# Projection and expert matmuls of a vision tower in column tiles of 32 tokens

## The chip, the cores and the metric

The kernel runs on one core of a Trainium2 chip. The metric is the device time of one execution in microseconds (us). A core has engines that run side by side: TensorE (PE; its weight loads are listed apart as PEld), VectorE (DVE), ScalarE (ACT), GpSimd (POOL) and SyncE (SP), which here issues all transfers..

## What is computed

Eight images are cut into 4x4 patches, embedded in 128 channels, and pass one transformer block: attention with 8 heads of 16 channels over 3138 tokens (3136 patches and two class tokens) and a feed-forward layer that picks one of 16 experts per image.

```python
h = tok(x)                      # 8 images x 3138 tokens x 128
h = h + attn(layernorm(h))      # 8 heads of 16, rotary, softmax, then out @ Wproj.T + bproj
z = layernorm(h)
scores = softmax(mean(z, axis=1) @ Wg + bg)
idx = argmax(scores)
h = h + gate * (z @ We[idx] + be[idx])
```

All of it is in float32. The change concerns two products, `out @ Wproj.T` (the projection) and `z @ We[idx]` (the expert).

## The kernel before, in words

**The loop.** A loop over the 8 images, unrolled over the 8 heads, does attention. The scores of a head are a strip-wise row of 50 strips (25 tiles of 128 keys, each for two halves of 1570 queries), cut into 78 units of 1008 columns. For each unit TensorE computes the scores into one of three PSUM slots (`qk`, L1119, two row tiles of the array, 128 keys wide), ScalarE exponentiates it into a ring of six units (L652), and TensorE multiplies strips of it by the values (`pv`, L1142): four column tiles of 32 output partitions each, j = 0 to 3, which take 393 or 391 query columns each.

**The order on TensorE** is written out by hand in groups of three units, 26 groups per head: the scores of the next group's three units, then at most one part of other work (`background`), then one or two strips of values. `qk` waits until ScalarE has read the unit that held its slot (`probs`); `pv` waits for the exponentials of its strip.

**The other work** belongs to other images. While image b is attended, image b+1 is embedded and turned into queries, keys and values (`before_piece`), and image b-1 is finished (`after_piece`): its projection, routing, gate and expert. Tables (`A_AT`, `C_AT`) say in which head and group each part stands. The project and expert pieces are 7 each, of four tiles of 128 tokens (the last has one, of 66 tokens), and a part is one tile: 25 project and 25 expert parts per image, in heads 3 to 7. With image 0 there is no earlier image; the last image is finished behind the loop, with nothing beside it. A project or expert part is one matmul: 128 tokens are the stationary operand, the weights the moving one, the output 128 tokens by 128 channels in a quarter of a PSUM bank (L1063 and L1066):

```python
last = nc.tensor.matmul(bank[0:r, at:at + C], NUM[:, t * P:t * P + r], WP[:],
                        start=True, stop=True)
```

Each float32 matmul shows in the trace as two weight loads and two passes. When a piece's last part is done, `c_issued` tells VectorE, which adds the four tiles to the residual (L879) and takes statistics (L696), or scales and adds the expert's (L902). PSUM bank `PO[0]` or `PO[1]` is used for it, whichever the values leave free in that half of the head.

In the profile the project parts' stationary operand and the numerator `NUM` have the name XN, whose memory it is.

Of the kernel before, what the change touches and what calls it, by code (L numbers as in the profile page):

```python
# [21 lines left out]
C = 128  # L22
# [4 lines left out]
P = 128  # L27
# [65 lines left out]
def parts_of(kind, g):  # L93
    return {"rows": 1, "query": 2, "key": 2, "route": 1, "gate": 1}.get(kind, GROUPS[g][1])
# [87 lines left out]
def rows_of(t):  # L182
    return LAST if t == NT - 1 else P


def vit_tower(nc, io, out):
# [20 lines left out]
    with ctx:  # L207
        def sb(name, shape, dt=F32):
            return ctx.enter_context(nc.sbuf_tensor(name, shape, dt))
# [13 lines left out]
        WP = sb("WP", [C, C])  # L223
# [18 lines left out]
        NUM = XN[:, :, :].rearrange("p t c -> p (t c)")[:, 0:N]  # L242
        XNT = sb("XNT", [C, SPAN])
# [30 lines left out]
        WS = sb("WS", [C, C])  # L274
# [733 lines left out]
        def _(pe):  # L1008
            def tiles(kind, g, part):

                return range(4 * g + part, 4 * g + part + 1)
# [35 lines left out]
            def after_piece(turn, i, bank, part):  # L1047
                kind, g = C_PIECES[i]
                if kind == "route":
                    pe.wait_ge(routed, 4 * turn + 1)  # L1050
                    last = nc.tensor.matmul(bank[0:1, 0:EXPERTS], mean[:], WG[:], start=True, stop=True)
                elif kind == "gate":
                    pe.wait_ge(routed, 4 * turn + 4)
                    pe.wait_ge(expert_in, 32 * turn + 32)
                    nc.tensor.matmul(bank[:, 0:1], ones[:], gate[:], start=True, stop=True)
                    last = nc.tensor.matmul(bank[:, 4:4 + C], ones[:], BS[:], start=True, stop=True)
                else:
                    if part == 0 and kind == "project" and g == 0:
                        pe.wait_ge(attn_ready, turn + 1)
                    for t in tiles(kind, g, part):  # L1060
                        r, at = rows_of(t), (t % 4) * C
                        if kind == "project":
                            last = nc.tensor.matmul(bank[0:r, at:at + C], NUM[:, t * P:t * P + r], WP[:],  # L1063
                                                    start=True, stop=True)
                        else:
                            last = nc.tensor.matmul(bank[0:r, at:at + C], XNT[:, t * P:t * P + r], WS[:],  # L1066
                                                    start=True, stop=True)
                if part == parts_of(kind, g) - 1:
                    last.then_inc(c_issued, 1)
# [54 lines left out]
            def pv(b, h, k):  # L1124
# [10 lines left out]
                for j in range(4):  # L1135
# [3 lines left out]
                    for c0, c1 in spans:  # L1139
# [13 lines left out]
                             stop=True).then_inc(bound_step, 1)  # L1153
# [4 lines left out]
            for i in range(NA):  # L1158
                if i == 2:
# [3 lines left out]
                                     start=True, stop=True).then_inc(folded, 1)  # L1163
# [15 lines left out]
            with pe.Fori(0, B) as b:  # L1179
                for h in range(HEADS):  # L1180
                    a_at, c_at = A_AT.get(h, {}), C_AT.get(h, {})

                    def background(i):

                        bank = bank_of(i)
                        if i in c_at:
                            piece, part = c_at[i]
                            with pe.If(b > 0):
                                if part == 0:

                                    pe.wait_ge(o_out[bank], HEADS * b + h + 1 - bank + 1)
                                    if piece:
                                        pe.wait_ge(c_drained, NCP * b + piece)
                                after_piece(b, piece, PO[bank], part)
                        if i in a_at:
                            piece, part = a_at[i]
                            with pe.If(b < B - 1):
                                if part == 0:

                                    pe.wait_ge(o_out[bank], HEADS * b + h + 1 - bank + 1)  # L1200
                                    if piece:
                                        pe.wait_ge(a_drained, NA * following(b) + piece)
                                    if pieces_in(c_at, bank):
                                        pe.wait_ge(c_drained, NCP * b + pieces_in(c_at, bank)[-1] + 1)
                                before_piece(following(b), piece, PO[bank], part)
# [33 lines left out]
            for i in range(NCP):  # L1239
                if i == NG:  # L1240
                    for g in range(NG):
                        turn(g, S[g % 2][:, 0, :])
                pe.wait_ge(c_drained, NCP * B + max(i - 1, 0))
                for part in range(parts_of(*C_PIECES[i])):
                    after_piece(B, i, PO[i % 2], part)
# [55 lines left out]
```

## Time and profile before

| | |
|---|---|
| median of 3 runs | 4945.57 us (4943.84 to 4946.53) |
| the profiled execution | 4943.42 us |
| its span in the profile | 4941.6 us |
| granted TensorE clock, mean | 0.988 |
| TensorE matmuls busy | 4631.2 us (94%) |
| ScalarE busy | 4604.9 us (93%) |
| VectorE busy | 1203.5 us (24%) |

Busy time is the time in which at least one instruction of the engine runs; instructions of TensorE and ScalarE overlap, so a mean duration times a count is more than it. The granted clock is a share of the full 2.4 GHz. A row of a group of instructions gives line, engine, operation, output and inputs, then count, busy us and mean ns, then the idle time of the engine ahead of them and what ended it. A released wait names who ended it.

### The profile page before, as it was taken

Reading aid. Unit: us, or ns where it says so; the run is one execution under the profiler, and the core shown is the slowest. Engines: PE = TensorE matmul, PEld = TensorE weight load, DVE = VectorE, ACT = ScalarE, POOL = GpSimd, SP = SyncE. Lnnn points to the kernel's source line nnn. Section 1 sums busy time; section 2 is a strip of 40 time slices with the busy share of each in tenths; the row PEclk is TensorE's granted clock in tenths of the full one; section 3 lists DMA queues with packets and bytes.
Section 4 is the critical chain, followed back from the end, with each engine's and each line's share of the span. In section 5 each row is a group of like instructions: output and inputs, shape, how many; then the busy total and the mean of one; then the engine's idle time right before and its main releaser. Section 6 shows DMA issues by size and latency. Waiting matters only on the chain.

```text
span 4941.6 us, 119277 instructions
## 1 busy us (share of the span) xinstructions
PE 4631.2 (94%) x42394; PEld 2320.3 (47%) x42394; DVE 1203.5 (24%) x2773; ACT 4604.9 (93%) x5018; POOL 64.4 (1%) x76
## 2 busy tenths in 40 slices
PE   4899999999999999999999999999999999999994
PEld 3444444554445444444444544445444554444442
DVE  6103101333012420135011440124301333000304
ACT  0899999999999999999999999999999999999992
POOL 0000000000000000000000000000000000000000
PEclk9999999999999999999999999999999999999996
DMA  4323322432334431442323432352332541333212
GB/s 139 69 66 86 66 43 56 103 93 44 63 67 100 89 55 42 94 102 57 69 50 102 90 64 48 66 106 76 61 63 49 117 87 36 58 58 75 37 30 69
DMA packets 133910, 351.64 MB, mean 71 GB/s; under 512 B 22157, under 2 KB 94496, under 8 KB 119584
## 3 DMA queue, kind: packets, MB, share of 16 engines
q1 hardware_dynamic: 133328, 343.66, 33.5%
q8 instruction: 392, 6.42, 0.6%
q14 instruction: 190, 1.56, 0.1%
HBM read 224.79 MB, written 118.78 MB: 70 GB/s over the span
## 4 chain that ended last, share of the span: by engine, by line
PE 69%; ACT 20%; issue 6%; DVE 3%; DMA 1%; ACTq 1%; SPq 0%; DVEq 0%
PE PO L1142 33%; PE S L1119 29%; ACT E L652 20%; PE PO L1063 2%; PE PO L1043 1%; PE PO L1066 1%; PE PO L1033 1%; PE PO L1036 1%; ACTq L650 0%; ACTq L645 0%; DVE QB L774 0%; DVE PARTS L789 0%; DVE QB L784 0%; DVE QSH L783 0%; DMA XNT<-rows_scratch 0%
## 5 line engine op out<-in xcount | busy, mean ns | idle before, releaser
L652 ACT ACTIVATE E<-S 128x1008 f32<-128x1008 f32 x4992 | 4598.5, 1040 | 232.6 <-PE S L1119 208.2
L1142 PE MATMUL PO<-E,VX 128*32 128x393 f32 (+4 forms) x27136 | 2476.8, 482 | 10.4 <-issue 6.6
L1119 PE MATMUL S<-QA,KA 50*128 50x504 f32 (+30 forms) x13120 | 1993.4, 392 | 161.3 <-ACT E L652 84.0
L1119 PEld LDWEIGHTS S<-QA,KA 50*128 50x128 f32 x13120 | 1206.7, 183 | 1397.2 <-ACT E L652 1205.3
L1142 PEld LDWEIGHTS PO<-E,VX 128*32 128x32 f32 x27136 | 799.2, 109 | 980.4 <-issue 497.5
L909 DVE COPY OB<-PO 128x393 f32<-128x393 f32 x128 | 72.5, 567 | 1081.8 <-PE PO L1142 1079.0
L1043 PE MATMUL PO<-XNT,WQK 51*128 51x224 f32 x448 | 138.1, 398 | 30.5 <-DVE QB L774 30.1
L738 DVE COPY H<-PO 128x512 f32<-128x512 f32 (+1 forms) x56 | 35.5, 634 | 523.8 <-PE PO L1033 523.3
L760 DVE TENSOR_TENSOR VRES<-PO,BV 128x512 f32<-128x512 f32 (+1 forms) x56 | 35.4, 634 | 494.0 <-PE PO L1036 494.0
L902 DVE SCALAR_TENSOR_TENSOR VRES<-PO,gcol,VRES 128x512 f32<-128x512 f32 (+1 forms) x56 | 38.6, 693 | 463.5 <-PE PO L1066 463.2
L774 DVE TENSOR_SCALAR QB<-PO,BQK 128x448 f32<-128x448 f32 (+1 forms) x112 | 76.6, 684 | 306.9 <-PE PO L1043 303.3
L879 DVE TENSOR_TENSOR VRES<-PO,H 128x512 f32<-128x512 f32 (+1 forms) x56 | 35.4, 633 | 426.1 <-PE PO L1063 425.9
L1063 PE MATMUL PO<-WP,XN 128*128 128x128 f32 (+1 forms) x400 | 94.0, 329 | 36.2 <-DVE XN L867 34.1
L627 POOL COPY VX<-VH 128x400 f32<-128x400 f32 x64 | 55.2, 862 | 4643.1 <-DMA VH<-v_scratch 3695.2
L806 DVE STREAM_TRANSPOSE XNT<-XN 32x800 f32<-32x800 f32 x112 | 112.3, 1003 | 2.5
L1043 PEld LDWEIGHTS PO<-XNT,WQK 51*128 51x128 f32 x448 | 80.9, 203 | 46.8 <-DVE QB L774 36.9
L1066 PE MATMUL PO<-WS,XNT 128*128 128x128 f32 (+1 forms) x400 | 93.3, 326 | 1.3 <-DVE VRES L902 1.3
L1063 PEld LDWEIGHTS PO<-WP,XN 128*128 128x128 f32 (+1 forms) x400 | 59.7, 195 | 73.8 <-issue 68.0
L1036 PE MATMUL PO<-WV,XNT 51*128 51x128 f32 (+1 forms) x400 | 80.2, 294 | 14.4 <-DVE XNT L797 14.4
L1033 PE MATMUL PO<-WE,DX 51*128 51x128 f32 (+1 forms) x400 | 79.6, 293 | 0.0
L1036 PEld LDWEIGHTS PO<-WV,XNT 51*128 51x128 f32 (+1 forms) x400 | 69.7, 201 | 18.9 <-issue 14.7
L1066 PEld LDWEIGHTS PO<-WS,XNT 128*128 128x128 f32 (+1 forms) x400 | 58.7, 191 | 35.1 <-issue 24.7
(97 smaller groups left out, 938.0 us busy)
## 6 DMA issues: line engine op xcount, KB each, us to landing
QA<-qk_scratch SPq DMA_DIRECT2D x384, 196.1 KB
KA<-qk_scratch SPq DMA_DIRECT2D x384, 196.1 KB
qk_scratch<-PARTS SPq DMA_DIRECT2D x96, 448.0 KB, 3.3
o_scratch<-OB SPq DMA_DIRECT2D x128, 196.5 KB, 2.0
v_scratch<-VRES SPq DMA_DIRECT2D x32, 400.0 KB, 2.6
VH<-v_scratch SPq DMA_DIRECT2D x64, 200.0 KB, 2.9
DX<-r_scratch SPq DMA_DIRECT2D x48, 196.5 KB
XN<-o_scratch SPq DMA_DIRECT2D x48, 196.5 KB
```

The lines of the kernel that those rows point to most:

```text
L627: nc.gpsimd.tensor_copy(VX[par][:, :, 0:HD], VH[par][:]).then_inc(v_staged, 1)
L652: nc.scalar.activation(E[:, at:at + UW].rearrange("p (n w) -> p n w", w=BW), S[u % SLOTS][:, :, 0:BW], ACT.Exp, scale=SCALE).then_inc(prob ...
L774: nc.vector.tensor_scalar(QB[:, 0:w], bank[:, 0:w], BQK[:, side:side + 1], None, ALU.add).then_inc(a_drained, 1)
L806: last = nc.vector.transpose(XNT[32 * j:32 * j + 32, :].rearrange("p (t c) -> p t c", c=P)[:, :, 32 * i:32 * i + 32], XN[32 * i:32 * i + 3 ...
L909: nc.vector.tensor_copy(OB[:], PO[half][:, 0:JW]).then_inc(o_out[half], 1)
L1033: last = nc.tensor.matmul(bank[0:r, at:at + C], XS[:, t * P:t * P + r], WE[:], start=True, stop=True)
L1036: last = nc.tensor.matmul(bank[0:r, at:at + C], XR[:, t * P:t * P + r], WV[0:FK, :], start=True, stop=True)
L1043: last = nc.tensor.matmul(bank[:, x:y], WQK[0:FK, side, :], XR[:, s + x:s + y], start=True, stop=True)
L1063: last = nc.tensor.matmul(bank[0:r, at:at + C], NUM[:, t * P:t * P + r], WP[:], start=True, stop=True)
L1066: last = nc.tensor.matmul(bank[0:r, at:at + C], XNT[:, t * P:t * P + r], WS[:], start=True, stop=True)
L1119: last = nc.tensor.matmul(S[u % SLOTS][0:r, n, at:at + w], KA[par][rows_, kt * P:kt * P + r].bitcast(F32R), QA[par][rows_, q0:q0 + w].bitc ...
L1142: last = nc.tensor.matmul(PO[half][32 * j:32 * j + 32, to:to + c1 - c0], VX[par][0:r, kt, :], E[0:r, c0 % EW:c0 % EW + c1 - c0], start=kt ...
```

## The change

The one matmul of a part becomes four, of 32 tokens each, whose outputs lie at partitions 0, 32, 64 and 96 of the same quarter of the bank: tile by tile in the array's four column tiles. The moving operand is the same 128 columns of weights in each. The tile of 66 tokens becomes 32, 32 and 2. The signal stays on the last matmul of a piece.

```diff
                     for t in tiles(kind, g, part):
                         r, at = rows_of(t), (t % 4) * C
-                        if kind == "project":
-                            last = nc.tensor.matmul(bank[0:r, at:at + C], NUM[:, t * P:t * P + r], WP[:],
-                                                    start=True, stop=True)
-                        else:
-                            last = nc.tensor.matmul(bank[0:r, at:at + C], XNT[:, t * P:t * P + r], WS[:],
+                        src, w = (NUM, WP) if kind == "project" else (XNT, WS)
+
+                        for y in range(0, r, 32):
+                            m = min(32, r - y)
+                            last = nc.tensor.matmul(bank[y:y + m, at:at + C], src[:, t * P + y:t * P + y + m], w[:],
                                                     start=True, stop=True)
```

On TensorE, at a project part of the loop (head 3), the instructions from the scores (L1119) to the wait ahead of the values (L1129) stand so:

```order
 L1119 MATMUL S<-QA,KA 128x504 x2
 L1188 COMPARE_AND_BRANCH
-L1063 MATMUL PO<-WP,XN 128x128
+L1066 MATMUL PO<-WP,XN 32x128 x4
 L1188 UNCONDITIONAL_BRANCH
 L1129 REGISTER_ALU
```

One matmul of 128 output partitions became four of 32 in its place; what stands ahead and behind is as it was.

On TensorE, behind the loop, where the last image is finished (L1078 are transposes of the normalised rows, L1055 and L1056 the gate):

```order
-L1063 MATMUL PO<-WP,XN 128x128 x24
-L1063 MATMUL PO<-WP,XN 66x128
+L1066 MATMUL PO<-WP,XN 32x128 x98
+L1066 MATMUL PO<-WP,XN 2x128
 L1078 MATMUL S<-ident,XN 128x128 x24
 L1078 MATMUL S<-ident,XN 128x66
```

Here 25 matmuls became 99, one after the other on the engine; the expert's 25 change in the same way. The other engines' instructions are the same in both kernels.

## Rows read from the trace of the kernel before

**Rows 1.** The page, busy time, share and instructions of each engine:

```profile
PE 4631.2 (94%) x42394; PEld 2320.3 (47%) x42394; DVE 1203.5 (24%) x2773; ACT 4604.9 (93%) x5018; POOL 64.4 (1%) x76
```

**Rows 2.** The page, costliest groups: xcount | busy us, mean ns | idle before, releaser:

```profile
L652 ACT ACTIVATE E<-S 128x1008 f32<-128x1008 f32 x4992 | 4598.5, 1040 | 232.6 <-PE S L1119 208.2
L1142 PE MATMUL PO<-E,VX 128*32 128x393 f32 (+4 forms) x27136 | 2476.8, 482 | 10.4 <-issue 6.6
L1119 PE MATMUL S<-QA,KA 50*128 50x504 f32 (+30 forms) x13120 | 1993.4, 392 | 161.3 <-ACT E L652 84.0
...
L1142 PEld LDWEIGHTS PO<-E,VX 128*32 128x32 f32 x27136 | 799.2, 109 | 980.4 <-issue 497.5
...
L1063 PEld LDWEIGHTS PO<-WP,XN 128*128 128x128 f32 (+1 forms) x400 | 59.7, 195 | 73.8 <-issue 68.0
```

**Rows 3.** Who waited for whom: us in total, times, longest us:

```profile
PEld S L1119 <- ACT E L652: 1205.3, 2486, 3.4
...
DVE VRES L879 <- PE PO L1063: 425.9, 50, 12.5
...
ACT E L652 <- PE S L1119: 208.2, 164, 131.7
```

**Rows 4.** Exponentials in stretches, start:end length, busy (x), clock, DMA share, GB/s:

```profile
363.27:723.55 360.28, 356.27 (x391) 1.00 0.33 64
2124.91:2494.62 369.71, 361.24 (x392) 1.00 0.34 67
621.34:643.11 21.77, 21.77 (x25) 1.00 0.01 2
2388.82:2412.09 23.27, 22.55 (x26) 1.00 0.01 2
4742.20:4765.45 23.25, 22.56 (x25) 1.00 0.01 2
405.83:408.50 2.67, 2.67 (x5) 1.00 0.21 75
2167.48:2170.71 3.23, 2.85 (x5) 1.00 0.35 133
```

**Rows 5.** Timeline, image 3, head 3, a group with a project part: start, length:

```profile
2170.16 0.99 PE L1119 MATMUL S<-QA,KA 50*128 50x286 f32 x8
...
2171.08 0.30 PEld L1063 LDWEIGHTS PO<-WP,XN 128*128 128x128 f32 x2 [0.24 <-issue]
2171.08 0.49 PE L1063 MATMUL PO<-WP,XN 128*128 128x128 f32 x2
2171.50 0.16 PEld L1142 LDWEIGHTS PO<-E,VX 128*32 128x32 f32 x8
2171.50 1.53 PE L1142 MATMUL PO<-E,VX 128*32 128x393 f32 x18
...
2172.96 1.12 PE L1119 MATMUL S<-QA,KA 50*128 50x402 f32 x8
```

**Rows 6.** Timeline, image 0, head 7, a group without a part:

```profile
702.41 1.25 PE L1119 MATMUL S<-QA,KA 50*128 50x504 f32 x8
...
703.59 1.52 PE L1142 MATMUL PO<-E,VX 128*32 128x393 f32 x16
...
705.04 1.33 PE L1119 MATMUL S<-QA,KA 50*128 50x504 f32 x8
```

**Rows 7.** Timeline, image 0, head 7, a group with one strip of values:

```profile
714.48 0.86 PE L1142 MATMUL PO<-E,VX 128*32 128x393 f32 x8
```

**Rows 8.** The chain that ended last, behind the loop: start, length:

```profile
4881.58 5.47 PE PO L1063 x24
4887.08 0.70 DVE VRES L879
4887.80 0.87 DVE STATS L696 x4
4888.67 0.60 DVE VRES L879
...
4928.84 4.07 PE PO L1066 x32
```

## The prediction

> **What bounds the kernel now.** I read the page's busy times first. TensorE and ScalarE stand level, 94% and 93% [rows 1], so shares alone don't say which of them a shorter matmul helps. The costliest groups [rows 2] show the two big streams: one exponential (L652) per unit of scores, 4992 of them, and the score and value matmuls; the projection and expert parts are small groups beside them. The waits [rows 3] then show both directions: weight loads of the scores wait 1205.3 us for ScalarE, in 2486 places, and ScalarE waits 208.2 us for scores, of which 131.7 us is one wait, the start. So in the loop ScalarE mostly sets the pace, and TensorE is late only now and then.
>
> Where it is late is read from stretches [rows 4]. Heads 3 to 7 hold all project and expert parts of a turn. While image 0 is attended there is nothing of an earlier image to project, and these five heads take 360.28 us; while image 3 is attended they take 369.71 us, with the same exponentials. The 9.43 us more are the 50 parts: 0.19 us each. Eight groups of head 6 say the same (21.77 against 23.27 us), and the last image's head 6 too (23.25). A single group of three units takes 2.67 us there while ScalarE is fed, and 3.23 us in the same place once parts run [rows 4]. The granted clock is 1.00, the upper level (2.4 GHz), in all of them, with and without parts.
>
> The timeline shows how a part does that. In a group with one [rows 5] TensorE runs eight score matmuls, then the part (it starts at 2171.08), then the value matmuls (their first weights at 2171.50): the part takes 0.42 us of TensorE, and the next scores begin 2.80 us after the first. In a group without [rows 6] the value matmuls follow the scores directly, 2.63 us from scores to scores, and the scores there run drawn out (1.25 us instead of 0.99 [rows 5]) because they wait for ScalarE: that is TensorE's slack, and a part of 0.42 us overdraws it by 0.19.
>
> **The change, part by part.** *A part in the loop.* Before: two weight loads of 128 columns and two matmul passes, 0.42 us. How much of it is streaming? Four column tiles of the value matmuls stream at once: a group with one strip lasts 0.86 us [rows 7], with two 1.52 us [rows 6], so a strip costs 0.66 us for two passes of 393 columns, 0.84 ns per column and pass. 128 columns in two passes are 0.215 us. The other 0.205 us of the part are its first wide load, which nothing covers, and the joint at which the array goes over from 128 output columns to tiles of 32.
>
> After: four tiles of 32 tokens, each with two narrow loads and two passes of the same 128 columns of weights. If they run side by side as the value tiles do, they stream 0.215 us again. But the joint from the scores to tiles of 32, which every group pays anyway [rows 6], is now passed ahead of the part; the value matmuls follow it as a second strip follows a first, with their loads under the pass before. So a part costs 0.215 instead of 0.42 us: 0.205 us saved. No row shows four tiles that read the same moving columns. The lower end of the part's cost is nothing at all (then the five heads take image 0's time), the upper end all eight matmuls in turn, 8 x 0.1075 = 0.86 us. I take 0.215, because the nearest rows are the value tiles, in the same mode directly behind it.
>
> By a rule of the Trainium skill (TensorEngine Tiling, When to Use Tiling) column tiling is for a stationary operand of at most 64 columns. This one has 128, the array is full either way, and by that rule alone the sum would be no gain. The rows agree as far as streaming goes, 0.215 us before and after; they differ in the 0.205 us beside it.
>
> *Sum over the loop.* 50 parts in each of 7 turns of the loop are 350, and 350 x 0.205 = 72 us of TensorE. Not all of it can come back: ScalarE's pace caps it at 7 x 9.43 = 66 us. And groups differ. In the start times of the exponentials the 50 groups per image lie between 0 and 0.56 us above the same group of image 0 (first pair: 3.23 against 2.67 [rows 4]); where a group has more than 0.205, only 0.205 returns. Cutting each of the 50 at 0.205 leaves 7.7 of the 9.43 us, 54 us over seven turns. The truth lies between 54 and 66, nearer 54, since score slots keep TensorE from working far ahead; I take 57 us.
>
> *The last image.* Its 50 parts run behind the loop, with no scores or values beside them. There TensorE streams wide matmuls back to back, 24 in 5.47 us and 32 in 4.07 [rows 8], loads covered, and VectorE's addition and statistics (0.60 and 0.87 us per four tiles) take over as the bound. Column tiles stream equally long, so I cost this at nothing, with 2 us to either side; VectorE covers it, and without that cover each 0.1 us more per tile would be 5 us.
>
> *What else moves.* Instructions grow by 12 per part, on TensorE alone; no wait, transfer or signal is added, and the signal stays on the last matmul. VectorE is late nowhere: it waits 425.9 us for the projections [rows 3], so parts that end earlier find it ready. ScalarE is next in line: with the parts' lateness gone it sets the pace in most groups.
>
> *Sum.* The profiled execution took 4943.4 us (its span is 4941.6, the rest lies around it): 4943.4 - 57 = 4886.4. The median of the runs, 4945.6, is 2.2 above it, so I forecast **4889 us**, 1.1% less.
>
> **Rivals.**
> *Only the load gets shorter.* If the part keeps a joint of its own before the value matmuls (another bank of PSUM, another moving tensor), what is saved is the load's width alone: 195 against 109 ns [rows 2], 0.086 us. Cut group by group as above that is 28 us over the seven turns: 4918 us. For it: no row parts the 0.205 us into load and joint. Against: the value matmuls change the moving tile and the bank's partitions from tile to tile without a gap.
>
> *The narrow loads are not covered.* Then each part costs its two passes, 0.215, and two narrow loads in the open, 2 x 0.109 [rows 2]: 0.43 us, 0.013 more than today, 350 times 5 us: 4950 us, no change that can be told. Against it: two strips of value matmuls last 1.52 us with all loads under them but the first. For it: under 393 columns a load has 0.33 us to hide, under 128 only 0.11, about its own length. The Trainium skill (TensorE: Matmul & The Clock Gate, Part 3, The mechanism) says that loads overlap matmuls in flight only where their row groups differ, and column tiles share all rows. By that rule this rival would hold; the trace disagrees for the value tiles.
>
> *Slower: instructions don't come fast enough.* A part now issues 16 loads and matmuls where it issued 4. All that the value strips prove as a lasting rate is 32 of them in 1.52 us, 48 ns each. At that rate a part takes 16 x 0.048 = 0.77 us, 0.35 more than now, in the loop 350 x 0.35 = 122 us: 5068 us. The point at which it decides is 0.42 / 16 = 26 ns per instruction. Against it: eight loads of 109 ns each lie within 0.16 us [rows 5], so they start some 7 ns apart, and the four passes of a tile row are not bound by issue but by 393 columns.
>
> **How the numbers follow.** The forecast, with 4880 to 4892 as its own range (66 and 54 us), gets 0.73; the shorter load alone 0.10; uncovered loads 0.07; issue 0.05; 0.05 is left for what I don't see. The range of 8 in 10 has to reach the second case and 2 us of the last image: 4876 to 4920, which leaves out some 0.17. A measurement of this kernel tells about 0.2% (10 us) from no change. Faster by more: 0.73 + 0.10 and 0.02 of the rest, 0.85; within: 0.07 + 0.01, 0.08; slower: 0.05 + 0.02, 0.07.
>
> **What would show it.** In the changed profile the distance from a part's first load to the first value load is 0.21 to 0.24 us, where it was 0.42; the five heads of an image after the first take 361 to 362 us; ScalarE's wait for scores falls, and TensorE's waits for ScalarE in groups with a part come back; the chain behind the loop stays within 2 us. Wrong would be: 0.33 us between them (the joint stays), 0.42 or more (loads in the open, or issue, which would show as matmuls of one pass over 25 ns apart), or a part of 0.21 us while the five heads stay at 369 (then something other than the parts made TensorE late).

## The result, and the profile after

The changed kernel takes 4914.1 us (median of 6 runs, 4910.8 to 4920.1) against 4944.8 us: the ratio is 0.9938, with a 95% interval of 0.9925 to 0.9951. That is 31 us less, where 57 were forecast. The profiled execution is the slowest of the six, 4920.1 us; its span of 4918.2 us is 23.4 us below that of before.

The page of the changed kernel, busy times and the costliest groups (columns as in [rows 1, 2]):

```profile
PE 4606.0 (94%) x44762; PEld 2303.8 (47%) x44762; DVE 1203.0 (24%) x2773; ACT 4584.7 (93%) x5018; POOL 64.0 (1%) x76
...
L652 ACT ACTIVATE E<-S 128x1008 f32<-128x1008 f32 x4992 | 4578.3, 1037 | 229.5 <-PE S L1119 209.3
...
L1066 PE MATMUL PO<-WP,XN 128*32 128x128 f32 x1584 | 82.6, 290 | 37.2 <-DVE XN L867 34.5
```

1584 narrow matmul passes stand for the 400 wide ones of the projection, and they keep TensorE busy for 82.6 us in union. Who waited for whom in the changed kernel:

```profile
PEld S L1119 <- ACT E L652: 1250.6, 2660, 3.3
...
ACT E L652 <- PE S L1119: 209.3, 116, 131.5
```

TensorE's waits for ScalarE grew by 45 us, from 1205.3 in 2486 places to 1250.6 in 2660 [rows 3]: a good part of what TensorE no longer does, it now waits. ScalarE's waits for scores became fewer (116 for 164) but no shorter in sum (209.3 for 208.2); in heads 3 to 7 of image 3 alone they fell from 4.2 to 2.4 us.

The timeline of the changed kernel at the same place as [rows 5], two groups with a part:

```profile
2167.28 0.99 PE L1119 MATMUL S<-QA,KA 50*128 50x286 f32 x8
...
2168.20 0.16 PEld L1066 LDWEIGHTS PO<-WP,XN 128*32 128x32 f32 x8 [0.24 <-issue]
2168.20 0.42 PE L1066 MATMUL PO<-WP,XN 128*32 128x128 f32 x8
2168.33 0.24 PEld L1142 LDWEIGHTS PO<-E,VX 128*32 128x32 f32 x8
2168.44 1.50 PE L1142 MATMUL PO<-E,VX 128*32 128x393 f32 x18
...
2169.87 1.31 PE L1119 MATMUL S<-QA,KA 50*128 50x402 f32 x8
2170.68 0.18 PEld L1119 LDWEIGHTS S<-QA,KA 50*128 50x128 f32 x2 [0.29 <-ACT E L652]
2171.11 0.16 PEld L1066 LDWEIGHTS PO<-WP,XN 128*32 128x32 f32 x8 [0.24 <-issue]
...
2172.78 0.49 PE L1119 MATMUL S<-QA,KA 50*128 50x504 f32 x2
```

Three things are to be seen. The part is as short as it was costed: the value weights load 0.14 us after the part's first load (0.137, the same in the parts of both products; the lines give 0.13 by rounding), under its second pass, and the value matmuls start 0.24 us after it; from the part's first load to the next scores it is 1.67 us, where it was 1.88 (2171.08 to 2172.96 [rows 5]). That is 0.21 us saved. The first group gives it back in full: from scores to scores 2.60 us, where it was 2.80. The second group, counted in the same way, gives nothing: from 2169.87 to 2172.78 it is 2.91 us. In the kernel before the scores that follow [rows 5] start here:

```profile
2175.88 0.49 PE L1119 MATMUL S<-QA,KA 50*128 50x504 f32 x2
```

so its second group took 2.92 us. What fills the second group now is the third scores' wait of 0.29 us for ScalarE, at 2170.68. It is the wait for the slot that ScalarE has yet to read.

The exponentials of the changed kernel in stretches: heads 3 to 7 of images 0 and 3, eight groups of head 6, and head 0 of images 1 and 2 (columns as in [rows 4]):

```profile
362.53:726.01 363.48, 356.09 (x391) 1.00 0.33 63
2122.25:2486.41 364.16, 358.62 (x391) 1.00 0.34 68
...
2382.68:2405.04 22.36, 22.20 (x26) 1.00 0.01 2
726.01:806.31 80.30, 72.00 (x79) 0.91 0.19 41
1313.40:1393.40 80.00, 71.93 (x78) 0.91 0.20 41
```

and head 0 of the same images in the kernel before:

```profile
723.55:800.86 77.31, 72.03 (x78) 0.96 0.22 42
1314.00:1391.35 77.35, 72.07 (x79) 0.96 0.21 42
```

The five heads with parts fell from 369.71 to 364.16 us [rows 4], by 5.5 us, not to 362. And head 0, which has no project or expert part, grew by 3 us. The granted clock shows where. All engines in stretches at the start of image 1, the changed kernel (length, busy time of PE, PEld, DVE, ACT and POOL, each with its count, then granted clock, DMA share, GB/s):

```profile
726.01:728.60 2.59, 0.48 (x8) 0.00 (x0) 0.57 (x1) 2.59 (x3) 0.00 (x0) 1.00 0.16 59
728.60:742.20 13.60, 10.31 (x57) 5.31 (x59) 0.00 (x0) 5.86 (x7) 0.52 (x1) 0.50 0.50 99
```

and the kernel before:

```profile
726.40:733.20 6.80, 4.05 (x21) 2.00 (x24) 0.00 (x0) 2.76 (x3) 0.52 (x1) 0.50 0.47 98
...
733.20:742.20 9.00, 8.92 (x93) 4.94 (x86) 0.00 (x0) 8.07 (x10) 0.00 (x0) 1.00 0.90 133
```

The timeline of TensorE at the same place, the changed kernel:

```profile
729.10 0.46 PE L1119 MATMUL S<-QA,KA 50*128 50x116 f32 x1 [2.61 <-ACT E L652]
732.34 1.69 PE L1119 MATMUL S<-QA,KA 50*128 50x504 f32 x7 [2.79 <-issue]
733.96 2.84 PE L1142 MATMUL PO<-E,VX 128*32 128x393 f32 x16
```

At each image's end TensorE jumps back to the head of its loop and stands for some 6 us with hardly a matmul (2.61 and 2.79 us here, 2.30 and 2.75 in the kernel before); the clock falls to the lower level, 1.2 GHz, in both kernels, and two strips of values take 2.84 us in place of 1.52 [rows 6]. Before, it was given back 6.8 us later at each of the seven starts; in this execution after 13.7 us at four, 10.2 at two and 6.8 at one.

The sum closes, from the start times of the exponentials: images 1 to 7 have 2542.1 us in heads 3 to 7 where they had 2580.5 (-38.4), and 553.5 in head 0 where they had 540.4 (+13.1); image 0 is 2.7 us longer, and heads 1 and 2 are 0.5 shorter. That makes -23.1 of the -23.4 us; the other 0.3 lies ahead of the loop. Behind the loop nothing changed (from the last exponential's start 96.2 us in both).

### The profile page after: what moved, and what is told of

It is laid out like the page before. It is cut to its first block, busy times and chain, and to the rows that moved or that the text cites. A ratio compares the mean times of both kernels' runs of the same rounds, so it can differ in the third digit from the quotient of the medians.

```text
span 4918.2 us, 124013 instructions
## 1 busy us (share of the span) xinstructions
PE 4606.0 (94%) x44762; PEld 2303.8 (47%) x44762; DVE 1203.0 (24%) x2773; ACT 4584.7 (93%) x5018; POOL 64.0 (1%) x76
## 4 chain that ended last, share of the span: by engine, by line
PE 68%; ACT 21%; issue 6%; DVE 3%; DMA 1%; ACTq 1%; SPq 0%; DVEq 0%
PE PO L1142 32%; PE S L1119 30%; ACT E L652 21%; PE PO L1066 2%; PE PO L1043 1%; PE PO L1033 1%; PE PO L1036 1%; ACTq L650 0%; ACTq L645 0%; DVE QB L774 0%; DVE PARTS L789 0%; DVE QB L784 0%; DVE QSH L783 0%; DMA XNT<-rows_scratch 0%; DVE QB L782 0%
## 5 line engine op out<-in xcount | busy, mean ns | idle before, releaser
L652 ACT ACTIVATE E<-S 128x1008 f32<-128x1008 f32 x4992 | 4578.3, 1037 | 229.5 <-PE S L1119 209.3
L1119 PE MATMUL S<-QA,KA 50*128 50x504 f32 (+30 forms) x13120 | 2028.2, 394 | 160.5 <-ACT E L652 76.6
L1119 PEld LDWEIGHTS S<-QA,KA 50*128 50x128 f32 x13120 | 1212.5, 184 | 1429.6 <-ACT E L652 1250.6
L1142 PEld LDWEIGHTS PO<-E,VX 128*32 128x32 f32 x27136 | 834.8, 109 | 938.1 <-issue 462.3
L1066 PE MATMUL PO<-WP,XN 128*32 128x128 f32 x1584 | 82.6, 290 | 37.2 <-DVE XN L867 34.5
L1036 PE MATMUL PO<-WV,XNT 51*128 51x128 f32 (+1 forms) x400 | 80.3, 295 | 15.1 <-DVE XNT L797 15.1
L1066 PE MATMUL PO<-WS,XNT 128*32 128x128 f32 x1584 | 82.0, 288 | 1.9 <-DVE VRES L902 1.9
L781 DVE STREAM_SHUFFLE QSH<-QB 128x448 f32<-128x448 f32 (+1 forms) x112 | 74.1, 661 | 0.9
L1033 PEld LDWEIGHTS PO<-WE,DX 51*128 51x128 f32 (+1 forms) x400 | 71.7, 205 | 5.1 <-DVE H L738 0.8
```

Of the source, the lines that this page charges most:

```text
L652: nc.scalar.activation(E[:, at:at + UW].rearrange("p (n w) -> p n w", w=BW), S[u % SLOTS][:, :, 0:BW], ACT.Exp, scale=SCALE).then_inc(prob ...
L781: nc.vector.stream_shuffle(QSH[:, 0:w], QB[:, 0:w], swap)
L1033: last = nc.tensor.matmul(bank[0:r, at:at + C], XS[:, t * P:t * P + r], WE[:], start=True, stop=True)
L1036: last = nc.tensor.matmul(bank[0:r, at:at + C], XR[:, t * P:t * P + r], WV[0:FK, :], start=True, stop=True)
L1066: last = nc.tensor.matmul(bank[y:y + m, at:at + C], src[:, t * P + y:t * P + y + m], w[:], start=True, stop=True)
L1119: last = nc.tensor.matmul(S[u % SLOTS][0:r, n, at:at + w], KA[par][rows_, kt * P:kt * P + r].bitcast(F32R), QA[par][rows_, q0:q0 + w].bitc ...
```

## The experiments

My theory after the result: the joint is gone as forecast; ScalarE's slots keep part of it; and the rest was lost at the image starts, to a clock that came back later, by timing and not by the change's instructions. All runs are compared with the kernel before on the same chip.

**Half the change.** The expert stays whole.

```diff
-                        for y in range(0, r, 32):
-                            m = min(32, r - y)
+                        step = 32 if kind == "project" else P
+                        for y in range(0, r, step):
+                            m = min(step, r - y)
```

> Only the project parts are in column tiles of 32, the expert parts stay whole. Theory (a part in tiles takes some 0.2 us less of TensorE, of which about 0.12 us comes back per part; what is lost again comes from TensorE's low clock at the image starts): heads 3 to 7 of image 3 fall from 369.7 us by about half of what the change gave there (5.6 us), to 366.5 to 367.5; a project part is some 0.24 us from its first load to the first value matmul, an expert part 0.42 us; the image starts (head 0, 77.3 us before, up to 80.3 in the changed kernel) may lie anywhere between 77 and 81, whatever the number of instructions. Total 4920 to 4940 us. Rival (the longer instruction stream slows the image starts): head 0 lies half way, about 78.7 us, in most images.

Measured: 4930.1 us, ratio 0.9970 (0.9957 to 0.9982). Heads 3 to 7 of image 3, and head 0 of image 1:

```profile
2119.70:2487.27 367.57, 359.85 (x391) 1.00 0.34 67
724.58:802.08 77.50, 71.99 (x79) 0.96 0.20 42
```

Over images 1 to 6 the five heads take 366.8 to 367.6 us: half of what the whole change gave (the one shown is the highest, 0.1 us outside). Head 0 lies at 77.0 to 78.2 us, as before; half of the instructions added did not add half of the 3 us. A project part is 0.24 us from its first load to the first value matmul and an expert part 0.42, as expected.

**Wider tiles.** Two matmuls of 64 tokens, so that the part is narrower than the array but not in the tiles of the values.

```diff
-                        for y in range(0, r, 32):
-                            m = min(32, r - y)
+                        for y in range(0, r, 64):
+                            m = min(64, r - y)
```

> Each part as two matmuls of 64 tokens, not four of 32. Theory (what is saved is the joint, since the part now runs in the tiles that the values use): with tiles of 64 the joint ahead of the values stays, and only the load gets shorter; from a part's first load to the first value load 0.33 to 0.40 us, against 0.42 whole and 0.14 (0.24 to the first value matmul) in tiles of 32; heads 3 to 7 of image 3 at 367.5 to 369.7 us; total 4930 to 4945 us. Rival (any narrower load saves it, the tile width doesn't matter): 0.25 us or less, heads 3 to 7 at 364 to 366 us, total 4910 to 4925 us.

Measured: 4943.3 us (4937.8 to 4950.0), ratio 0.9997 (0.9987 to 1.0007): no change in the total. Its timeline at the same place:

```profile
2178.54 0.20 PEld L1066 LDWEIGHTS PO<-WP,XN 128*64 128x64 f32 x4 [0.24 <-issue]
2178.54 0.44 PE L1066 MATMUL PO<-WP,XN 128*64 128x128 f32 x4
2178.91 0.16 PEld L1142 LDWEIGHTS PO<-E,VX 128*32 128x32 f32 x8 [0.17 <-issue]
```

The value loads come 0.37 us after the part's first load and no longer under it: 0.05 us better than whole, from the narrower load. The other 0.16 us need tiles of the same width as the values'. Heads 3 to 7 of image 3 take 368.7 us. The total hides this small gain: in the profiled execution, one of the longest of ten, heads 3 to 7 of images 1 to 7 are 8.9 us shorter than before, but head 0 of these images is 9.3 us longer and image 0 is 5.5 us longer. The Trainium skill (TensorEngine Tiling, Key Properties) says that changing the tiling mode, not just the tile, drains TensorE; this run agrees, with 0.37 against 0.14 us to the value loads.

**Almost no parts.** One matmul of 32 tokens with 4 weight columns is left of each part; the kernel leaves out the rest of both products.

```diff
-                        for y in range(0, r, 32):
+                        for y in range(0, 32, 32):
                             m = min(32, r - y)
-                            last = nc.tensor.matmul(bank[y:y + m, at:at + C], src[:, t * P + y:t * P + y + m], w[:],
+                            last = nc.tensor.matmul(bank[y:y + m, at:at + 4], src[:, t * P + y:t * P + y + m], w[:, 0:4],
```

> Leaves out nearly all of the projection and of the expert product: of each part only one matmul of 32 tokens with 4 columns of weights remains, so that the signals stay. It measures the floor. Theory: heads 3 to 7 of image 3 at 360 to 361 us, as in image 0, so a whole part cost 0.19 us and a part in tiles still costs 0.08 us; with image starts between 77 and 81 us and a shorter end (no streams behind the loop, 3 to 6 us less) the total is 4868 to 4895 us. Rival (something beside the parts' TensorE time makes those heads long, the waits for VectorE or the branches): heads 3 to 7 stay at 363 us or more.

Measured: 4878.6 us, ratio 0.9866 (0.9849 to 0.9882). Heads 3 to 7 of image 3 and head 0 of image 1:

```profile
2107.32:2468.38 361.06, 356.35 (x391) 1.00 0.35 68
723.69:801.40 77.71, 72.00 (x79) 0.96 0.21 42
```

The floor is 360.4 to 361.1 us over images 1 to 6, so the cap that the prediction drew from image 0 (360.28) was right. The waits, signals and branches around the parts are all still there, so it is the parts' TensorE time that makes these heads long.

**Twice the narrow part.** All four matmuls are issued twice.

```diff
-                        for y in range(0, r, 32):
+                        for y in [*range(0, r, 32)] * 2:
```

> Each part's four matmuls in column tiles are issued twice, with the same result; a part then streams 0.43 us, as much of TensorE as a whole part with its joint did, with 32 instructions in place of 4. Theory (only TensorE's time per part counts): heads 3 to 7 of image 3 at 369 to 371 us, as with whole parts (369.7); total 4940 to 4965 us, by the image starts. Rival (the number of instructions counts): heads 3 to 7 above 374 us, or matmuls of one pass more than 25 ns apart.

Measured: 4992.4 us, ratio 1.0097 (1.0080 to 1.0114), more than expected. The part, and heads 3 to 7 of image 3:

```profile
2193.97 0.38 PEld L1066 LDWEIGHTS PO<-WP,XN 128*32 128x32 f32 x16 [0.24 <-issue]
2193.97 0.65 PE L1066 MATMUL PO<-WP,XN 128*32 128x128 f32 x16
2194.32 0.24 PEld L1142 LDWEIGHTS PO<-E,VX 128*32 128x32 f32 x8
2194.43 1.51 PE L1142 MATMUL PO<-E,VX 128*32 128x393 f32 x18
```

```profile
2147.81:2520.37 372.56, 361.12 (x391) 1.00 0.33 66
```

From first load to value matmul it is 0.46 us, not 0.43, and the five heads take 372.6 us, 1.6 over the range. Images 1 to 6 lie between 372.6 and 379.3 (image 2, which has a stretch of low clock in it); some 30 us over the seven images are in these heads, 9 in image 0 (one stop, in head 5, where the parts are jumped over), 7 behind the loop and 2 in head 0. So the theory holds for the slope, and not for all of the time. Four of the six images lie above 374 us, the rival's mark: with the stream doubled, the instructions themselves may cost something, and this run can't exclude it. The rival's other sign is absent: the four passes of a kind start 7 ns apart.

**Whole and narrow parts without the jump.** TensorE's loop over images is written out eight times; the other engines are as they were. With the loop go the tests of the image number at each part, so the jump is not the only thing taken out.

```diff
-            with pe.Fori(0, B) as b:
+            for b in range(B):
                 for h in range(HEADS):
...
-                            with pe.If(b > 0):
+                            if b > 0:
```

> The kernel before (whole parts) with TensorE's loop over the images written out eight times, so that TensorE doesn't jump back at an image's end; nothing else differs. Theory: the stops of some 6 us at each image start go, and with them the low clock there; head 0 of images 1 to 7 falls from 77.3 us to 73 to 75, heads 3 to 7 stay at 369 to 370. Total 4900 to 4925 us. It is the base for the next run. Rival (the stops at the image starts come from something else, the loads or ScalarE): head 0 stays at 77 us, total about 4945 us.

> The changed kernel (tiles of 32) written out in the same way. Theory (13 us of the change's gain were lost to TensorE's low clock behind the stops at the image starts, which hit by chance of timing): without stops heads 3 to 7 are at 364 us, head 0 is as in the run of whole parts written out, the clock doesn't fall inside the loop, and the changed kernel is 38 to 43 us faster than the whole parts written out. Rival (the longer instruction stream costs time by itself): the two written-out kernels differ by 30 us or less, with stops inside the heads.

Measured: whole parts 4901.7 us (4897.7 to 4902.6), ratio 0.9910 (0.9894 to 0.9927); narrow parts 4864.6 us (4862.7 to 4865.1), ratio 0.9836 (0.9819 to 0.9852). Heads 3 to 7 of image 3, head 0 of image 1 and of image 2, whole:

```profile
2108.51:2477.10 368.59, 360.55 (x391) 1.00 0.34 67
722.38:794.54 72.16, 71.72 (x79) 1.00 0.28 45
1306.41:1381.24 74.83, 71.81 (x78) 0.95 0.27 43
```

and narrow:

```profile
2096.47:2459.70 363.23, 358.13 (x392) 1.00 0.34 68
721.96:794.12 72.16, 71.72 (x79) 1.00 0.30 45
1300.34:1373.78 73.44, 71.81 (x78) 0.98 0.27 44
```

The stop at the image's start is gone; the longest wait of TensorE at the start of image 1 in the narrow kernel is this:

```profile
723.02 0.55 PE L1119 MATMUL S<-QA,KA 50*128 50x116 f32 x3 [0.64 <-ACT E L652]
```

Written out, the change is worth 37 us of medians, 1 us short of the range, and its heads 3 to 7 save 38.5 us over images 1 to 7, as they do in the loop (38.4). Head 0 falls by 4.6 us per image with whole parts (540.4 to 508.5 over seven), and with narrow ones by 6.2 against the first profile in the loop and 5.4 against the second. Heads 3 to 7 fall too, by some 7 us over the seven images in either kernel (whole parts: 368.6 us, just under the range), and no jump lies there; the tests taken out are the likely reason, which no run shows by itself. The clock still falls at some starts, for 3.4 us at most of them, so that part of the expectation missed. The narrow parts written out beat both kernels, by 80 us against the one before.

**The part between the value strips.** It stands behind the first strip, in the same tiles, with no joint more.

```diff
-                        if (h, i) != MAXIMA_AT:
+                        between = i in c_at and C_PIECES[c_at[i][0]][0] in ("project", "expert")
+                        if (h, i) != MAXIMA_AT and not between:
                             background(i)
-                        for k in GROUP_STRIPS[i]:
+                        for n, k in enumerate(GROUP_STRIPS[i]):
                             pv(b, h, k)
+                            if between and n == 0:
+                                background(i)
```

> The changed kernel with each project and expert part moved from ahead of the value strips to between the first and the second (behind the only one, where there is one); the same instructions in another order, with no joint more. Theory (what limits a group with a part is the way from the moment ScalarE frees a slot through the third scores, the part, the values and the next scores; the part lies on it in either place): heads 3 to 7 of image 3 stay at 363 to 365 us; total within 8 us of the changed kernel by the image starts. Rival (the second value strip waits for its exponential, and that wait eats the gain): the part fills that wait, and heads 3 to 7 fall to 361 to 362 us.

Measured: 4910.5 us, ratio 0.9932 (0.9915 to 0.9949). Heads 3 to 7 of image 3:

```profile
2116.03:2480.66 364.63, 358.68 (x391) 1.00 0.34 68
```

No fall, and a total within 8 us: the second strip's wait for its exponential is not what keeps the gain. Head 0 takes 543.4 us over images 1 to 7, 3 us more than before and not 13, with the same instructions as the changed kernel.

**The changed kernel again.**

> The changed kernel once more, unchanged: another profile of it. Theory (the low clock behind the stops lasts 6.8, 10.2 or 13.7 us by chance of timing): heads 3 to 7 at 363.5 to 364.5 us again, while head 0 of single images differs from the first profile by 1 to 3 us, and goes with the low stretch of that image: 77.0 to 77.5 us where it lasts 6.8 us, near 80 where 13.7. Rival (the changed kernel's image starts are longer by its instructions): head 0 repeats image by image.

Measured: 4912.6 us, ratio 0.9932 (0.9915 to 0.9948). Heads 3 to 7 of image 3, head 0 of image 1 and of image 6:

```profile
2118.43:2482.48 364.05, 358.64 (x392) 1.00 0.35 68
728.04:805.48 77.44, 72.00 (x78) 0.96 0.21 42
3654.48:3734.34 79.86, 71.94 (x79) 0.91 0.19 41
```

The five heads repeat to 0.6 us in each of images 1 to 6. Head 0 does not: image 1 has 77.4 us, where it had 80.3; image 4 has 79.7, where it had 77.4. In both profiles a granted clock of 0.91 goes with 80 us and 0.96 with 77. Single images stray from the expected times (image 5: 78.2 us with a low stretch of 6.8), but the order holds. Over all eight profiles of kernels with the loop, at the 48 starts of images 1 to 6, head 0 takes 76.7 to 78.4 us where the low stretch (granted clock 0.50) lasts 6.8 us (30 starts, 77.5 in the mean), 78.1 to 79.7 where it lasts 10.2 (11 starts, 78.5) and 79.7 to 80.3 where it lasts 13.7 (7 starts, 80.0).

## Why the prediction was right in its direction and off in its size

The time lies within the stated range of 4876 to 4920 us, but not in the forecast's own, 4880 to 4892. The range reached so far up for the rival of the shorter load, which did not happen; that it holds the measured time is luck.

*What bounds the kernel, and the cap:* right. With the parts all but gone the five heads take what image 0 takes.

*The joint:* right. A part in tiles of 32 saves 0.21 us of TensorE, 0.205 was forecast; tiles of 64 save 0.05. The distance that was named as its sign, 0.21 to 0.24 us from the part's first load to the first value load, is 0.24 to the first value matmul; the loads come earlier still, after 0.14, since they lie under the part's second pass. The rival of uncovered loads is out: the value loads start at 2168.33, while the first value pass, which follows the part's second, starts at 2168.44. The rule of the Trainium skill (TensorE: Matmul & The Clock Gate, Part 3, The mechanism), by which loads overlap only matmuls of other row groups, does not hold in these rows. The rival of slow issue is out too: eight loads start within some 0.05 us. The rival of the shorter load alone named a time (4918 us) next to the measured one, but for a reason that is refuted twice, by 0.14 us to the value loads and by the tiles of 64.

*What comes back of it:* the term that was mis-sized. I let each group keep only what exceeded 0.205 us, which left 1.7 us per image; 3.9 were left (364.16 against 360.28), so a part gave back 0.11 us, not 0.155, and seven turns 38 us, not 54 to 66. The cut took each group's lateness against image 0 as one that TensorE's time moves one for one. The start times of the exponentials (groups of three units, mean of images 1 to 6) show where that holds. The 50 parts stand in seven unbroken runs, and the first part of each run gave back 0.19 to 0.21 us, as costed. The other 43 gave back 0.10 us on average, though the groups of 23 of them had been 0.17 to 0.35 us longer than in the kernel almost without parts. The second profile and the two written-out kernels repeat both figures. The timeline suggests why: once ScalarE has caught up in one group, the third scores of the next wait for their slot (0.29 us at 2170.68), and the way from there through part, values and next scores is late again. Moving the part along this way changed little (364.63 us), as this reading wants. That the slot is the cause is read from the timeline; no run had more slots than the three, so this was not tried.

*The image starts:* not foreseen. I wrote that the clock is 1.00 with and without parts, and looked at heads 3 to 7 alone. Head 0 took 13 us back in the profiled execution and 8 in the second. It goes with the lower clock behind the jump's stop: the longer the clock stays low, the longer head 0. Written out, both kernels are rid of 4.6 to 6.2 us of head 0 per image, and the change's worth is 37 us. The added instructions are not the reason: with twice the narrow matmuls head 0 takes 2.4 us more than before over the seven images, with the same instructions in another order 3.0, and with tiles of 64, which add fewer, 9.3. Why the clock was given back after 6.8 us at all seven starts before, and after 6.8 to 13.7 with the change, stays open; the two profiles of the same kernel show that it isn't tied to the image.

*The last image:* right, no change. Of the two chains read for it [rows 8] the first ran at a granted clock of 0.50 and the second at 1.00, which the prediction does not say; as streaming takes equally long with narrow tiles, the cost of nothing came out all the same. *Image 0:* 2 to 3 us longer in head 4 in both profiles, beside a low stretch of 3.4 us; not tried further.

## What to carry to other kernels

Between two streams of matmuls, put what is small into the array tiling of its neighbour: the joint and the first load cost as much here as the small matmul's own streaming. When a shorter piece of one engine is to give back time in a loop of two, follow the way from the moment the other engine frees a buffer; only what shortens that way counts in every turn. Read the granted clock at the seams of a loop too, also those that the change doesn't touch.

## What was not expected of the hardware

At the jump back at the end of TensorE's long loop it stood for some 6 us, and the clock was at 0.50 for 6.8 to 13.7 us behind it. Writing the loop out was worth 43 us to the kernel before (4944.3 to 4901.7) and 48 to the changed one (4912.6 to 4864.6), more than the change itself; in the profiles of the kernel before, 32 of the 42 us lie in head 0. And a change that leaves a stretch alone can still move its time: head 0 differs by up to 3 us between two executions of one kernel.
